# An expert stage whose rows are gathered two experts ahead and turned before the down projection

## What was changed

GpSimd gathers the rows of experts 0 and 1 ahead of its loop and in the loop those of expert e + 2, still ahead of the scatter of expert e. TensorE transposes the rows of expert e + 1 between the up and the down projection of expert e, and no longer behind the down projection. ScalarE copies them ahead of the scaling of expert e's output, and no longer behind it. VectorE makes the picks one expert at a time, each followed by its read-out: the order picks 0, picks 1, read 0, picks 2, read 1 becomes picks 0, read 0, picks 1, read 1. The wait in `picks` falls away, as `read` in front of it already waited for a later value.

```diff
@@ gpsimd
             gather(0)
+            gather(1)
             for e in range(E):
-                if e + 1 < E:
-                    gather(e + 1)
+                if e + 2 < E:
+                    gather(e + 2)
                 scatter(e)
@@ tensor
                 if e + 2 < E:
                     find(e + 2)
+                if e + 1 < E:
+                    turn(e + 1)
                 pe.wait_ge(up_taken, (e + 1) * len(CH))
...
                 mm.then_inc(down_done, 1)
-                if e + 1 < E:
-                    turn(e + 1)
@@ scalar
                     act.activation(ht[0:m, c, :], ps_h[c % 2][0:m, 0, :], ACT.Silu, bias=bu[par][0:m, c:c + 1]).then_inc(up_taken, 1)
+                if e + 1 < E:
+                    take_turned(e + 1)
                 act.wait_ge(down_done, e + 1)
...
                 act.drain().then_inc(down_taken, 1)
-                if e + 1 < E:
-                    take_turned(e + 1)
@@ vector
             def picks(e):
 
-                if e >= 2:
-                    dve.wait_ge(found_done, e - 1)
                 for t in range(NT):
...
             picks(0)
-            picks(1)
             for e in range(E):
                 read(e)
-                if e + 2 < E:
-                    picks(e + 2)
+                if e + 1 < E:
+                    picks(e + 1)
```

## What the kernel has to compute

```python
b, s, h = x.shape
n_tok = b * s                        # 2048
k = n_tok // E                       # 256 tokens for each of E = 8 experts
xf = x.reshape(n_tok, h)
logits = xf @ Wr + br
Sm = jax.nn.softmax(logits, axis=-1)
G_t, idx_t = jax.lax.top_k(Sm.T, k)
G = G_t.T
idx = idx_t.T
tokens = xf[idx]
group = jnp.arange(E) // GS          # two experts share one up projection
Wu = W_up[group]
bu = b_up[group]
mid = jax.nn.silu(jnp.einsum('keh,ehf->kef', tokens, Wu) + bu)   # f = 682
out = jnp.einsum('kef,efh->keh', mid, W_down) + b_down
y = jnp.zeros_like(xf).at[idx].add(G[..., None] * out)
```

## Baseline

| What | Before |
| --- | --- |
| Median of three runs | 3194.85 us (3177.26 to 3195.8) |
| Profiled execution, its own time | 3195.46 us |
| Profiled execution, span of the trace | 3193.7 us |
| Mean granted TensorE clock | 0.873 |
| PE busy in the whole span | 2606.3 us (82%) |
| DVE busy | 1754.7 us (55%) |
| ACT busy | 1284.3 us (40%) |
| POOL busy | 288.8 us (9%) |

### Its profile

How to read it: one execution, slowest core, us unless ns; L and a number is a source line. 1 busy time by engine, 2 the same in 40 slices (tenths; PEclk the granted TensorE clock), 3 DMA queues, 4 the chain that set the end, 5 groups by cost and what they waited for, 6 DMA issues and landing times. The chain is left out here.

```text
span 3193.7 us, 56682 instructions
## 1 busy us (share of the span) xinstructions
PE 2606.3 (82%) x19672; PEld 1840.4 (58%) x19672; DVE 1754.7 (55%) x5737; ACT 1284.3 (40%) x2959; POOL 288.8 (9%) x318
## 2 busy tenths in 40 slices
PE   7999799679579999899387788799629599799875
PEld 5777565579457777565255566566416366455532
DVE  3555455310325556555788667555461266479854
ACT  5777344212126666454111254355202133255432
POOL 0000211100000000200000100111003300111010
PEclk9999999655589999999588899899759799899975
DMA  2000100113130000000100100000303200000000
GB/s 103 1 0 1 69 20 7 69 38 135 50 114 1 1 1 1 30 1 0 41 0 0 45 1 0 10 1 0 117 7 91 53 2 0 8 11 7 7 1 27
DMA packets 35415, 85.43 MB, mean 27 GB/s; under 512 B 11691, under 2 KB 21170, under 8 KB 30518
## 3 DMA queue, kind: packets, MB, share of 16 engines
q1 hardware_dynamic: 32182, 79.18, 6.9%
q0 software_dynamic: 3072, 4.20, 0.8%
HBM read 74.97 MB, written 8.39 MB: 26 GB/s over the span
## 5 line engine op out<-in xcount | busy, mean ns | idle before, releaser
L1298 DVE CUSTOM_DVE_ANT_0 l1a_s_sb<-l1a_ps_s,causal 128x128 f32<-128x128 f32 (+1 forms) x256 | 76.0, 353 | 106.4 <-PE l1a_ps_s L1150 106.2
L820 DVE CUSTOM_DVE_ANT_0 l0x_masked<-l0x_pair,l0x_table 128x256 f32<-128x256 f32 x256 | 90.8, 420 | 62.9 <-PE l0x_pair L540 62.3
L820 DVE CUSTOM_DVE_ANT_0 l1x_masked<-l1x_pair,l1x_table 128x256 f32<-128x256 f32 x256 | 90.7, 420 | 59.2 <-PE l1x_pair L540 58.8
L1288 DVE TENSOR_TENSOR l0a_s_sb<-l0a_s_sb,causal 128x512 f32<-128x512 f32 x64 | 44.7, 699 | 128.4 <-ACT l0a_s_sb L1229 128.4
L1243 ACT ACTIVATE l1a_p_sb<-l1a_s_sb,l1a_row_min 128x128 f32<-128x128 f32 (+1 forms) x256 | 112.5, 443 | 0.2
L2946 ACT ACTIVATE l3x_e<-l3x_pair 128x1024 f32<-128x1024 f32 x64 | 62.2, 1022 | 112.7 <-PE l3x_pair L2847 112.7
L824 DVE TENSOR_REDUCE l2x_peak<-l2x_pair 128x4 f32<-128x1024 f32 x64 | 75.4, 1220 | 36.0 <-PE l2x_pair L540 34.6
L2817 PE MATMUL l3x_pair<-l3x_qz,l3x_kz 32*128 32x256 f32 x1024 | 78.4, 416 | 16.6 <-DVE arena L2984 7.8
L1241 ACT ACTIVATE l0a_p_sb<-l0a_s_sb 128x128 f32<-128x128 f32 (+1 forms) x256 | 89.0, 352 | 3.2 <-DVE l0a_s_sb L1288 2.3
L820 DVE CUSTOM_DVE_ANT_0 l3a_masked<-l3a_pair,l3a_table 128x128 f32<-128x128 f32 (+1 forms) x256 | 73.5, 353 | 30.1 <-PE l3a_pair L540 29.7
L2984 DVE TENSOR_TENSOR arena<-l3x_pair,arena 128x1024 f32<-128x1024 f32 x56 | 68.6, 1225 | 37.2 <-PE l3x_pair L2817 23.3
(11 more groups left out here) (749 smaller groups left out, 6716.6 us busy)
## 6 DMA issues: line engine op xcount, KB each, us to landing
l0f_w<-in_l0f_w_first SPq DMA_DIRECT2D x16, 1024.0 KB, 6.7
l0f_w<-in_l0f_w_second SPq DMA_DIRECT2D x8, 1024.0 KB, 5.8
l2f_wd<-in_l2f_wd SPq DMA_DIRECT2D x8, 768.0 KB
arena<-in_l0f_w_slot SPq DMA_DIRECT2D x2, 2048.0 KB, 8.0
arena<-in_l2a_rpb SPq DMA_DIRECT2D x1, 2144.0 KB
l2a_rpb_t<-in_l2a_rpb_t SPq DMA_DIRECT2D x1, 2144.0 KB, 9.1
ctx_t<-in_ctx_t SPq DMA_DIRECT2D x1, 2048.0 KB, 16.6
l0x_mask_i<-in_l0x_mask SPq DMA_DIRECT2D x8, 256.0 KB, 2.8
```

The lines of the kernel that those rows point to most:

```text
L820: last = dve.tensor_tensor_reduce(masked[:, 2 * half + j, cols], src[:, j, cols], tab, 1.0, -3e38, ALU.add, ALU.max, peak[t % 2][:, i, at: ...
L1298: last = dve.tensor_tensor_reduce(s_sb[t % 2][:, j, cols], ps_s[j][:, cols], core.causal[:, i, 0:KEYS[i]], 1.0, 3e38, ALU.add, ALU.min, ro ...
```

## Expected

TensorE was taken to set the pace in the roughly 148 us stretch the change touches. 7 us from the hole plus 3 us from the read-out, 10 us off 3194.85 us, gave 3184 us, range 3170 to 3194 us.

## Measured

About level: a run takes 0.49% less time than it did.

| What | Before | After |
| --- | --- | --- |
| Median of 14 runs | 3190.31 us (3177.26 to 3197.13) | 3172.92 us (3166.28 to 3182.7) |
| Ratio, 95% interval | | 0.9951 (0.994 to 0.9961) |
| Profiled execution, span of the trace | 3193.7 us | 3168.8 us |
| Mean granted TensorE clock | 0.873 | 0.877 |
| PE busy in the whole span | 2606.3 us (82%) | 2577.2 us (81%) |

The change makes the kernel faster by 0.49%: 0.0049 of 3190.31 us is 15.6 us, with an interval of 12.4 to 19.1 us. The two medians themselves lie 17.4 us apart, within that interval.

What follows compares the result with a forecast made beforehand.

Steps and rivals of the forecast that it cites:

- likeliest outcome: Whole kernel: a change within 1%, chance 0.93, against 0.05 for faster and 0.02 for slower by over 1%.
- About 7 us go with the hole.: TensorE between transposes and up projection: ScalarE's copy runs behind the down projection, removing about 7 of 8.0 us of waits.
- the transposes stay at 0.66 us: TensorE, turn moved ahead of the down projection: transposes still cost 0.66 us and fill no hole.
- The strongest way to the other side is the clock.: Up projections: tighter order might cost all eight experts 1.55 us each, 12.4 us, giving about 3197 us; no separate chance.
- 3 us from the read-out.: Stage head: VectorE reads expert 0's index at once, gather starts some 3.3 us earlier, first turn 3.1 us earlier.
- Later gathers get a whole expert of lead, and no new wait.: Gathers after the first: a whole expert of lead, read-out and picks fit under other work, no new wait expected.

## Looking back

### Why the time came out below the prediction

The prediction put the change at 10 us: 7 us from the hole between turn and up projection (the turn is the transposes of an expert's gathered rows), 3 us from the earlier read-out of the first expert's indices. It named 3184 us with a range of 3170 to 3194 us, and 0.93 for a change within 1%. The medians are 3190.31 us before and 3172.92 us after, so direction, likeliest outcome and range held. The ratio of 0.9951 makes it 15.6 us, half as much again as the forecast. The time came out 11 us below 3184 us, and 4.5 us of that have nothing to do with the change: the forecast started from a median of three runs of the kernel before, 3194.85 us, and 14 runs gave 3190.31 us. That the range held is owed to its width, since one term of the sum was missing. "Stage" is the time of the eight experts in one trace, from the first picks to the last scaled output: 146.00 us before, 126.75 us after.

- **The main cause.** TensorE stood still for 1.04 us in each of seven experts, waiting for ScalarE's copy of the transposed rows. With a wait of 1.00 us put back at that place in the changed kernel and nothing else undone, the stage took 15.28 us longer than in the changed kernel, and the whole kernel ended at 0.9997 of the time before (0.9982 to 1.0012). The pause costs twice: by its length, and, behind some of the pauses, by matmuls that run at about half the clock.
- **"About 7 us go with the hole."** Right in mechanism, too small in size. Outside the slow up projections the experts gave 9.65 us. An expert of 15.23 us became one of 13.93 us, so 1.30 us went and not 1.04 us: the forecast had the transposes stay at 0.66 us, but with matmuls right behind them the down projection starts 0.47 us after they do, and its first half takes 2.95 us for 3.03 us. In the seventh expert, which has no index to find, the transposes fill a wait of 0.56 us for the last Silu, where the forecast had them fill no hole.
- **"The strongest way to the other side is the clock."** This is the step that failed. An up projection of 7.14 us beside one of 5.59 us was seen, and was taken for something that a tighter order might bring to all experts; the sum put its removal at nothing. It was what the hole brought, and it went with the hole: 6.56 us less in the profiled pair. The trace of the kernel before had four such up projections among the seven behind a hole, so the price stood there to be read. In three traces with a pause of 1 us ahead of the up projection (the kernel before, the one with the read-out order alone, the one with the pause put back) 13 of 21 such up projections took 7.1 to 7.3 us, and the granted clock from the second expert on was 0.92 to 0.94. In four traces without it (the changed kernel, the one without the new read-out order, and the two with the pause filled) it was 0 of 28, at a clock of 1.00. DMA traffic does not tell the two kinds apart: in the kernel before, one up projection of 5.59 us ran at a DMA share of 0.95 and one of 7.26 us at 0.31. With the pause filled by 1.03 us of useless matmuls, the wait itself unchanged, the stage of the kernel before fell from 146.00 to 138.51 us, and 6.56 us of that lie from the second expert's up projection on.
- **The page that bears on it.** The Trainium skill, on the page "TensorE: Matmul & The Clock Gate" in the section "A second HAM failure mode: psum-queue depth-cycling", tells of a kernel whose short, frequent pauses between groups of matmuls make the clock go back and forth between its two levels. The traces here agree: pauses of 1.00 to 1.05 us, and 0.52 granted at the start of a slow up projection.
- **"3 us from the read-out."** In the traces it holds: 11.54 us from the first picks to the first turn for 14.58 us, 3.04 us less. In the whole time it can't be seen: with the new read-out order alone the ratio was 0.9996 (0.9983 to 1.001).
- **"Later gathers get a whole expert of lead, and no new wait."** Right. With the lead taken back to one expert, TensorE waited 23.4 us for the gathered rows in six turns and the kernel took 1.0056 of the time before (1.004 to 1.0071).

What stays open: the stage is 19.25 us shorter in the traces, the median kernel 15.6 us (12.4 to 19.1). Outside the stage the eight traces differ by up to 13.2 us (span less stage: 3037.6 to 3050.8 us) in parts where the program is the same, and how many up projections are slow may differ between executions of the kernel before. Which of the two takes the difference was not measured.

### What to carry to other kernels

On an engine that is otherwise never idle, price a short regular wait by more than its length: look at the durations of the same operation behind each such wait, and if some of them are longer, count that with the wait and not as a separate risk. A remedy that needs no rewrite is to give TensorE something to do in the pause: here it shortened the stage, but the whole kernel, at 0.9987 (0.9974 to 1.0), does not settle what it is worth, and a filling that outlasted the wait gave 0.9998 (0.9985 to 1.0011). The better one is to put the round trip through another engine behind work that is there anyway. Moving the consumer forward was only worth it here with its producer moved as far: the same early turn lost 0.56% with the gathers one expert ahead and won 0.49% with two.

### What had not been expected of the hardware

Useless work made the stage faster. Four passes of a matmul into an unread PSUM tile, 1.03 us in each of seven experts, took the slow up projections out of it, 6.56 us, as the clock then stayed at 1.00. And a pause of 1.00 us in an expert of 15 us, in which TensorE was busy 94% of the time (104.43 of 111.02 us), was enough for the clock to fall in five experts of seven, but not in all: which experts were hit differed between kernels with pauses of the same length.
